# The 51 steps of a graph kernel's second sweep, written out instead of looped

## The edit

The function that runs the second sweep's steps no longer splits them into head, loop and tail. On all five engines it writes the 51 steps out one after another; the loop over passes around them stays. The steps themselves, their order, buffers and semaphores are the same; group numbers become constants in place of values computed from the loop's index.

```diff
-UNROLL2, LAST2 = 4, 4
...
-        def steps2(eng, step, p):
-            run_steps(eng, UNITS, step, p, UNROLL2, LAST2)
+        def steps2(step, p):
+
+            for c in range(UNITS):
+                step(Step(c, p=p, total=UNITS))
...
-                steps2(sp, sweep2, p)
+                steps2(sweep2, p)
...
```

More of the change, by code:

```diff
@@ L828, in _ @@
             with pool.Fori(0, n_pass2) as p:
-                steps2(pool, sweep2, p)
+                steps2(sweep2, p)
                 pool.wait_ge(s_acc2, p * PAIRS + PAIRS)
@@ L1012, in _ @@
             with act.Fori(0, n_pass2) as p:
-                steps2(act, sweep2, p)
+                steps2(sweep2, p)
                 act.wait_ge(s_acc2, p * PAIRS + PAIRS)
@@ L1274, in _ @@
             with pe.Fori(0, n_pass2) as p:
-                steps2(pe, sweep2, p)
+                steps2(sweep2, p)
                 pe.wait_ge(s_acc2, p * PAIRS + PAIRS)
@@ L1797, in _ @@
                 start_pass2(p)
-                steps2(dve, sweep2, p)
+                steps2(sweep2, p)
                 dve.wait_ge(s_acc2, p * PAIRS + PAIRS)
```

## The program it belongs to

```python
w_ij  = mlp(edge_feats, rad_w0, rad_b0, rad_w1, rad_b1)      # silu(x @ w0 + b0) @ w1 + b1
w_ij += mlp(chi_scalar, sph_w0, sph_b0, sph_w1, sph_b1)      # 64 and 32 features, 256 hidden
q = (x @ wq)[receivers]; k = (x @ wk)[senders]; v = (x @ wv)[senders]   # 8 heads of 16
alpha = (q * w_ij * k).sum(-1) / sqrt(16) * cutoffs
out = segment_sum(alpha * v, receivers) / 16
x = layernorm(x + out)
```

## The kernel as it stood

| what | value |
|---|---|
| time, median of 3 | 1691.49 us (1691.41 to 1692.15) |
| profiled execution | 1685.36 us, span in the trace 1683.5 us |
| TensorE (PE) busy | 1535.1 us, 91% of the span |
| VectorE (DVE) busy | 1356.2 us, 81% |
| GpSimd (POOL) busy | 1215.7 us, 72% |
| ScalarE (ACT) busy | 955.0 us, 57% |
| gathers of the second sweep | 808, 802.5 us busy, mean 993 ns |
| gathers of the first sweep | 358, 354.6 us busy, mean 991 ns |
| mean granted TensorE clock | 0.98 |

### Its profile

How to read it: one execution, slowest core, us unless ns; L and a number is a source line. 1 busy time by engine, 2 the same in 40 slices (tenths; PEclk the granted TensorE clock), 3 DMA queues, 4 the chain that set the end, 5 groups by cost and what they waited for, 6 DMA issues and landing times.

```text
span 1683.5 us, 43509 instructions
## 1 busy us (share of the span) xinstructions
PE 1535.1 (91%) x12636; PEld 1426.1 (85%) x12636; DVE 1356.2 (81%) x3810; ACT 955.0 (57%) x1410; POOL 1215.7 (72%) x1201
## 2 busy tenths in 40 slices
PE   4379999999999759999999999999999999999995
PEld 3267988888898749998989898989898989898995
DVE  9988779797887457887888787888787878887886
ACT  3344646566565465665656565655555656565664
POOL 5677777777777247777777777777777777777772
PEclk9999999999999889999999999999999999999998
DMA  4133334343433286666666666666666666666673
GB/s 123 39 97 108 109 102 116 108 121 103 116 108 97 64 231 170 189 190 172 186 183 184 174 186 173 185 182 180 180 180 180 184 178 185 181 186 179 183 190 115
DMA packets 176755, 257.32 MB, mean 153 GB/s; under 512 B 80278, under 2 KB 91213, under 8 KB 176476
## 3 DMA queue, kind: packets, MB, share of 16 engines
q0 software_dynamic: 50240, 129.44, 29.1%
q1 hardware_dynamic: 123100, 124.61, 25.0%
q10 hardware_dynamic: 3264, 1.64, 0.3%
HBM read 232.76 MB, written 22.79 MB: 152 GB/s over the span
## 4 chain that ended last, share of the span: by engine, by line
PE 66%; POOL 13%; issue 8%; DVE 7%; DMA 3%; ACT 1%; DVEq 1%; SPq 1%; POOLq 0%; ACTq 0%
PE bank L1084 33%; POOL arena L794 13%; PE bank L1092 12%; PE bank L1066 9%; PE bank L1068 4%; PE bank L1122 3%; PE bank L1218 3%; DVE arena L1323 2%; DMA arena<-xs_d,idx 1%; DMA idx<-in_src_e 1%; PE bank L1114 1%; DVE xsplit L1454 1%; DVE late L1670 1%; ACT nodes L948 0%; DVE red L1687 0%
## 5 line engine op out<-in xcount | busy, mean ns | idle before, releaser
L784 POOL DMA_INDIRECT arena<-kv_d,idx x808 | 802.5, 993 | 273.2 <-issue 259.8
L1084 PEld LDWEIGHTS bank<-w,hid 128*128 128x128 f32 x6464 | 781.9, 192 | 27.2 <-issue 1.9
L1084 PE MATMUL bank<-w,hid 128*128 128x128 f32 x6464 | 790.9, 276 | 0.0
L900 ACT ACTIVATE hid<-bank,b 128x512 f32<-128x512 f32 x808 | 500.6, 683 | 273.1 <-PE bank L1068 260.2
L794 POOL DMA_INDIRECT arena<-xs_d,idx x358 | 354.6, 991 | 128.8 <-issue 124.5
L1066 PE MATMUL bank<-xsplit,w_hi 128*128 128x512 f32 x808 | 347.7, 441 | 26.3 <-DVE xsplit L1454 26.3
L1454 DVE TENSOR_TENSOR xsplit<-xraw,xsplit 64x256 fp32r<-64x256 f32 x808 | 288.0, 414 | 7.3 <-ACT xsplit L892 1.0
L1092 PE MATMUL bank<-onehot,late 128*128 128x126 f32 x1616 | 219.2, 285 | 33.6 <-DVE late L1708 31.7
L1092 PEld LDWEIGHTS bank<-onehot,late 128*128 128x128 f32 x1616 | 196.7, 195 | 36.9 <-DVE late L1708 33.6
L892 ACT ACTIVATE xsplit<-xraw 64x1024 fp32r<-64x1024 f32 x202 | 210.7, 1044 | 2.6 <-DMA xraw<-in_sph_t 1.7
L884 ACT ACTIVATE bank<-b_full 128x512 f32<-128x512 f32 x199 | 119.3, 599 | 160.4 <-DVE late L1708 158.8
(11 more groups left out here) (159 smaller groups left out, 1358.6 us busy)
## 6 DMA issues: line engine op xcount, KB each, us to landing
xraw<-in_rad_t SPq DMA_DIRECT2D x207, 128.0 KB
xraw<-in_sph_t SPq DMA_DIRECT2D x414, 64.0 KB
late<-relrow_d SPq DMA_DIRECT2D x103, 256.0 KB, 3.9
w_sb<-w_d SPq DMA_DIRECT2D x52, 256.0 KB
w_d<-w_sb SPq DMA_DIRECT2D x51, 256.0 KB
arena<-kv_d,idx POOLq DMA_INDIRECT x808
arena<-xs_d,idx POOLq DMA_INDIRECT x358
qwin<-q_d SPq DMA_DIRECT2D x101, 31.5 KB
```

The costliest lines, as they stand in the source:

```text
L784: pool.indirect_dma_start(gath[:, k, t * width:(t + 1) * width], None, table, bass.IndirectOffsetOnAxis(ap=idx[:, pair.slot(4), j * TILES ...
L900: act.activation(hid[:, s.slot(2), c, :], hid_ps[s.sub(4, c, 4 * s.total).slot(len(hid_ps))][:, :], ACT.Silu, bias=b0[:, c:c + 1]).then_in ...
L1084: mm = pe.matmul(w_ps[:, t * D:(t + 1) * D], hid[:, b, c, t * P:(t + 1) * P], w1[:, c, :], start=False, stop=(c == 3), skip_group_check=True)
```

## Measured

Change in run time: -0.67%.

The changed kernel takes 1680.2 us (median of 4, 1678.17 to 1680.74); the kernel before, beside it on the same chip, takes 1691.45 us. The ratio is 0.9933, with a 95% interval of 0.9917 to 0.9949: 11.2 us faster. The profiled execution of after took 1679.93 us, with a span of 1678.1 us and a mean granted clock of 0.983; that of before took 1685.36 us, 6 us less than its kernel's median.

What follows compares the result with a forecast made beforehand. The prediction took GpSimd's gathers to bound the written-out sweep, so that of the loop's cost only the lead at the end was won: 1691.5 - 4 = 1687.5 us, between 1681 and 1693.

Steps and rivals of the forecast that it cites:

- The loop costs VectorE 3.3 us and TensorE 3.2 us a turn; TensorE alone would win 40 to 50 us: Second sweep's loop turns: VectorE stops 3.3 us, TensorE 3.2 us; written out, TensorE alone would win 40 to 50 us.
- GpSimd sets nearly the same pace, and VectorE and TensorE will wait for gathers: In the sweep, GpSimd's gathers take 20.8 us a step against TensorE's 19.6; its lead is used up after some 12 steps.
- the turns' 31.5 us: VectorE's stops over ten loop turns, 31.5 us, were to return as many small waits for gathers.
- What is left is the lead at the end, 3 to 5 us, so 1691.5 - 4: At the sweep's end, the last gathered rows' use moves from 1660.05 to about 1656 us, gaining 3 to 5 us.
- the lead's 4 us: The gain subtracted from 1691.5 us, from using the last gather's rows sooner after that gather ends.
- The gathers' mean may shift by a per cent, either way: The mean time of GpSimd's 808 gathers, 0.99 us, may shift by a per cent: 8 us either way.
- The clock falls more often with many small waits, 1697 us: Rival: new small waits make TensorE's clock fall more often, ending at about 1697 us; slower by over 0.2% had chance 0.14.

## Review

### Why the prediction was right in its mechanism and too small in its size

**The cause of the outcome.** In the looped kernel VectorE stood still for about 3.3 us at each turn of its own loop, TensorE waited for it, and after some of these waits TensorE's clock fell to 1.2 GHz. With VectorE's steps alone written out the kernel took 1675.59 us; with all engines but VectorE written out it took 1690.77 us, as before (1690.55). The change took away these stops, worth 49.8 us where GpSimd isn't in the way (three quarters of the gathers: 1689.95 us looped, 1640.18 us written out). GpSimd's gathers, 1.29 us each from one start to the next, held the gain to 11.2 us.

**"The loop costs VectorE 3.3 us and TensorE 3.2 us a turn; TensorE alone would win 40 to 50 us": right.** Stops of about 32 us in ten turns and the slow clock behind some of them (a turn of 84.8 us against one of 81.4 us at full clock, with 648 matmuls each) make up the 49.8 us: with three quarters of the gathers the looped kernel's TensorE was idle 30.1 us between 700 and 1590 us, the written-out one's not at all, and about 22 us more (an estimate from matmul counts) went to the slower clock.

**"GpSimd sets nearly the same pace, and VectorE and TensorE will wait for gathers": right, by another road.** The lead of the gathers over their use fell from 16 us to 6.6 us in the first 72 groups (the forecast had it used up after some 12 steps, 48 groups) and stayed there; GpSimd's share of the chain that ended last rose from 13% to 47%. The forecast had VectorE wait for the rows. It did so for only 7.5 us. SyncE waited for gathers 374.7 us in all, 13.7 us before, and the feature loads behind that wait in its program came late: ScalarE waited 75.2 us for them and TensorE 31.3 us for ScalarE (28.1 us in a second trace). That the turns' 31.5 us would return as small waits was forecast; no run moved the feature loads, so the road is read from the waits alone.

**"What is left is the lead at the end, 3 to 5 us, so 1691.5 - 4": this step failed.** The sum let only the use of the last rows move and left the series of 808 gathers at its old length of 1048.5 us; a change of it stood beside the sum as 8 us either way and not in it. Six traces with all gathers in place, in us from the start of the span (the series runs from the first gather's start to the last one's end, the lead from there to the last use of k):

| what was written out | execution | first gather | series | lead | last use of k |
|---|---|---|---|---|---|
| nothing | 1685.36 | 604.5 | 1048.6 | 7.0 | 1660.1 |
| nothing, again | 1691.20 | 606.9 | 1049.5 | 9.5 | 1665.9 |
| all but VectorE | 1690.87 | 605.2 | 1048.0 | 10.8 | 1663.9 |
| all | 1679.93 | 603.1 | 1046.2 | 5.4 | 1654.7 |
| all, again | 1679.56 | 604.7 | 1042.6 | 5.4 | 1652.7 |
| VectorE alone | 1676.02 | 606.4 | 1039.9 | 4.5 | 1650.7 |

From the mean of the three with VectorE looped to the mean of the two of the changed kernel the last use came 9.6 us earlier: 4.3 us by a shorter series, where the sum had nothing; 3.7 us by the lead, where it had 4; and 1.6 us by an earlier first gather, which no run ties to the change. So the missing term is the gathers' own series. That the lead's 4 us came out is partly luck. The forecast had it go from 7.0 to about 3 us, and it went from 9.1 on average to 5.4: both ends were too low by about the same.

Reading one early execution hid this at first. Over 29 executions of the looped kernel, from 1685.76 to 1695.88 us, time and granted clock correlate at -0.90: a late end goes with more slow clock. The trace that the forecast read was of 1685.36 us, subtracted from a median of 1691.49 us, and beside the first trace of the changed kernel its last use of k lies only 5.4 us later. The changed kernel's eleven executions ended within 7 us of each other.

**"The gathers' mean may shift by a per cent, either way": it did shift, one way, and was missing from the sum.** With VectorE looped the 808 gathers took 992 to 995 ns each on average in three traces, with VectorE written out 983 to 991 ns in three others; 1% of 808 is 8 us. The range stopped at 1681 us, though 4 us of lead and 8 us of gathers together reach below it. In the timelines nearly all of the gathers' extra time lies beside one kind of work: in the first looped trace the 301 gathers that overlapped the subtractions by which VectorE splits the edge features (`xsplit`, line 1454 of the kernel before) took 1.06 us on average, the other 507 took 0.95 us. Beside these subtractions the mean is 1.06 to 1.07 us in the three looped traces and 1.03 to 1.06 us in the other three; away from them it is 0.95 to 0.96 us in all six. So the gain lies in how the two engines' work falls together; why it falls better written out stays open, as no run changed it alone.

**"The clock falls more often with many small waits, 1697 us": it did not come.** In windows of 200 us between 700 and 1500 us the granted clock is 0.99 to 1.00 in the first trace of the changed kernel, 0.98 to 1.00 in its second, and was 0.97 to 0.99 looped. The new waits are many and short; the old ones were single stops of 3 us.

The measured 1680.2 us lies 0.8 us below the range that began at 1681.

### What to carry to other kernels

Look at one turn of a loop in the timeline of each engine: a stop with no cause in the profile on one engine, just after its branch, is that engine's price for the loop, and only that engine's loop need be written out. Before adding up such stops, follow the nearest other engine's lead over its user through the stage; where it has little spare pace, the gain ends there. Where a long series of short operations sets the pace, give its length a term of its own in the sum: 0.4% of the series was as much here as the whole lead. And when the profiled execution's time differs from the median, as here by 6 us, profile a second one before reading a difference of that size from it.

### What the runs showed of the hardware

The cost of a loop's turn was to be seen on one engine only. The chain of waits of before, in order of time (start us, us, what), around one turn of VectorE:

```profile
1018.79 0.06 DVEq L122
1018.85 0.23 issue
1019.08 0.68 DVE late L1670
1019.76 2.57 issue
1022.34 0.10 DVEq L122
```

Line 122 is the loop's own (DVEq is VectorE's sequencer). Between its two instructions the sequencer passes 3.5 us (1018.85 to 1022.34), in which VectorE only finishes an operation that it already had. The Trainium skill, on the page "Runtime: NRT & Kernel Launch" (Instruction fetch mechanics), says that a taken branch whose target isn't in the engine's current window of instructions has to fetch it by a DMA before it goes on. The place and the absence of another cause agree with that; the fetch itself was not traced back, and no run here shows the size of that window. GpSimd, with 64 gathers a turn where VectorE has some 160 operations, had no gap over 0.33 us between two gathers in any trace with all gathers, looped or not, and TensorE, looped while VectorE was written out, had none that it waited for at its turns.

Written out, the five engines stream more program: over the whole span the instruction queues moved 2.57 MB in place of 1.63 MB and took 0.6% of the DMA engines' time in place of 0.4%. No stop comes back with it. The largest unexplained gaps of VectorE in the sweep of the first trace of the changed kernel are two of 2.5 us, ahead of an instruction that elsewhere waits for TensorE; a second trace of the same program has neither, and a trace of the looped kernel has two of the kind (2.4 and 2.1 us).
